# A decoder layer on eight cores: cross keys stacked by transfers through memory, and wider evictions

### Which function is being tuned?

```python
# x, ctx: (16, 256, 256) float32; 16 heads of 16 features; hidden 768
x = layernorm(x + self_attention(x, causal) @ w_o)              # scores / 16
q, k, v = x @ Wq.T + bq, ctx @ Wk.T + bk, ctx @ Wv.T + bv
x = layernorm(x + softmax(q @ k.T / 4) @ v @ Wo.T + bo)         # per head
x = layernorm(x + (silu(x @ wg.T) * (x @ wu.T)) @ wd.T)         # int weights / 127
```

### Which lines change?

The cross key stacks are no longer made by PE. ACT evicts the projected keys with their bias to `raw_ck` (`raw`), POOL makes the high (`high`) and the low part (`project`), SP writes both to memory (`spill`, two transfers of 256 KB) and reads them back into the stack (`fill`, six transfers of 128 KB, each to 16 partitions); the rows with the one are written once (`pad`). The fill waits for its whole spill. In SP's table the steps are `spill.ck0 fill.ck0 maxima.c0.0 spill.ck1 fill.ck1 maxima.c0.1`. The FFN weights come as gate, up and down, of 768 KB each: up is asked for behind the last maxima of s1, gate and down behind those of c1. Exponentials, causal masks, self projections, values, output and down evictions take both banks in one instruction. Products begin with the terms of the high parts before the low ones are ready. Roundings move between ACT, DVE and POOL, and all tables are in a new order.

```diff
+SPILLED = ['ck0', 'ck1']
+STACKED = {"q": (0, 0, 1), "k": (1, 0, 0)}
+TRANSFERS = {"pad": 2, "spill": 2, "fill": 6}
+ASKED_BEHIND = {"gate": ("c1", 1), "up": ("s1", 1), "down": ("c1", 1)}
...
+                if kind == "spill":
+                    for m in range(DK):
+                        for wait in ended(sp, "pool", ("project", what, m)):
+                            sp.wait_ge(*wait)
+                    for part, t in enumerate(projected[what[1]]):
+                        sp.dma_start(spilled[what][part].rearrange("(m p) t -> p m t", p=P),
+                                     t[:, int(what[2])].bitcast(f32)).then_inc(sem[signal("sp", step)], 16)
+                if kind == "fill":
+                    for wait in ended(sp, "sp", ("spill", what, 0)):
+                        sp.wait_ge(*wait)
+                    for block_of, part in enumerate(STACKED[what[1]]):
+                        heads = spilled[what][part].rearrange("(n a f) t -> a f n t", a=2, f=HD)
+                        for at in range(2):
+                            first = at * SLOT + block_of * HD
+                            sp.dma_start(stacks[what[0:2]][first:first + HD, :, cols(int(what[2]))].bitcast(f32),
+                                         heads[at]).then_inc(sem[signal("sp", step)], 16)
...
                 if kind == "scores":
                     for side in ("q", "k"):
...
+                        if name in SPILLED:
+                            for wait in ended(pe, "sp", ("fill", name, 0)) + ended(pe, "sp", ("pad", name[0:2], 0)):
+                                pe.wait_ge(*wait)
...
+                if kind == "raw":
...
+                    nc.scalar.activation(raw_ck[:, int(what[2]), n, :], bank_of(step)[:, 0:SEQ], ACT.Identity,
+                                         bias=b_qk[:, at:at + 1]).then_inc(sem["raw"], 1)
...
-                    nc.scalar.activation(probs[:, slot, 0:width], bank_of(step)[:, 0:width], ACT.Exp,
+                    nc.scalar.activation(probs[:, slot:slot + 2, 0:width], two_banks(step)[:, :, 0:width], ACT.Exp,
...
+                        ins = nc.scalar.copy(projected_parts[0][:, :, int(what[1]), n, :], two_banks(step)[:, :, 0:SEQ])
...
                 if kind == "load":
-                    pool.wait_ge(sem["max_sent_s1_1"], 16)
-                    pool.dma_start(flat(gate_up), w_gate_up).then_inc(arrived["gate_up"], 16)
-                    pool.dma_start(flat(down_w), w_down).then_inc(arrived["down"], 16)
+                    pool.wait_ge(sem["max_sent_%s_%d" % ASKED_BEHIND[what]], 16)
+                    if what == "down":
+                        pool.dma_start(flat(down_w), w_down).then_inc(arrived["down"], 16)
+                    else:
+                        at = ("gate", "up").index(what)
+                        pool.dma_start(gate_up[:, at].rearrange("p k f -> p (k f)"), w_gate_up[:, at]).then_inc(arrived[what], 16)
...
+                if kind == "high":
...
+                    nc.gpsimd.tensor_copy(projected["k"][0][:, int(what[2]), n, :], raw_ck[:, int(what[2]), n, :]).then_inc(sem["high_pool"], 1)
+                if kind == "project":
...
+                    nc.gpsimd.tensor_tensor(low, raw_ck[:, int(what[2]), n, :], high.bitcast(f32), ALU.subtract).then_inc(sem["drained_pool"], 1)
```

More of the change, by code:

```diff
@@ L50 @@
         project.s0.0@01 project2.s0.0 project.s0.1@23 project2.s0.1 stack.sq0.0@45 stack.sk0.0@67 project.s1.0@01
[L51 to L74, removed]
@@ L75 @@
-        chunk.1.3@34 down.0.4 chunk2.1.3.2 chunk.1.4@67 down.0.5 chunk.1.5@34 chunk2.1.4.5 down.1.0@15
-        down.1.1.2.3.4.5
+        stack.sq0.1@23 scores.s0.0@67 scores.s0.1@45 project2.s1.0 stack.sk0.1@23 scores.s0.2@67 project.s1.1@45
+        scores.s0.3@01 stack.sk1.0@23 scores.s0.4@67 project2.s1.1 scores.s0.5@01 maxima.s0.0@23 stack.sq1.0@67
+        scores.s0.6@23 scores.s0.7@01 value.sv.0@45 stack.sq1.1@67 exps.s0.0@23 value2.sv.0 exps.s0.1@01
+        scores.s1.0@67 exps.s0.2@23 scores.s1.1@45 exps.s0.3@01 scores.s1.2@67 stack.sk1.1@23 maxima.s0.1@45
@@ new lines @@
+        scores.s1.3@01 weigh.s0.0@6 weigh.s0.1 scores.s1.4@45 exps.s0.4@01 exps.s0.5@23 scores.s1.5@67 exps.s0.6@45
+        normalise.s0.0@01 exps.s0.7@23 scores.s1.6@67 scores.s1.7@45 turn.s0.0@01 weigh.s0.2@2 weigh.s0.3
+        maxima.s1.0@34 project.ck0.0@05 normalise.s0.1@67 project2.ck0.0 output.s0.0@12 turn.s0.1@34 maxima.s1.1@67
+        output.s0.1 exps.s1.0@34 output.s0.2 exps.s1.1@67 output.s0.3 value.sv.1@34 exps.s1.2@56 value2.sv.1
+        exps.s1.3@01 exps.s1.4@56 weigh.s1.0@7 transpose.x1.0@23 transpose.x1.1@01 exps.s1.5@45 weigh.s1.1
@@ new lines @@
+        exps.s1.6@01 project.cq0.0@26 exps.s1.7@34 project2.cq0.0 normalise.s1.0@01 weigh.s1.2@5 stack.cq0.0@37
+        weigh.s1.3 scores.c0.0@01 turn.s1.0@34 stack.cq0.1@27 normalise.s1.1@56 output.s1.0@34 scores.c0.1@01
+        output.s1.1 turn.s1.1@56 project.ck1.0@27 scores.c0.2@56 project2.ck1.0 scores.c0.3@01 output.s1.2.3
+        value.cv.0@56 maxima.c0.0@01 scores.c0.4@23 value2.cv.0 transpose.x1.3@01 transpose.x1.2@45 scores.c0.5@67
+        scores.c0.6@23 project.cq1.0@45 exps.c0.0@01 project2.cq1.0 exps.c0.1@23 scores.c0.7@67 exps.c0.2@01
@@ new lines @@
+        stack.cq1.0@45 stack.cq1.1@23 maxima.c0.1@67 exps.c0.3@01 scores.c1.0@45 weigh.c0.0@6 scores.c1.1@01
+        scores.c1.2@23 exps.c0.4@45 weigh.c0.1 scores.c1.3@01 exps.c0.5@45 exps.c0.6@67 normalise.c0.0@23
+        scores.c1.4@45 exps.c0.7@01 scores.c1.5@23 weigh.c0.2@6 maxima.c1.0@01 scores.c1.6@45 weigh.c0.3
+        scores.c1.7@23 turn.c0.0@01 value.cv.1@45 exps.c1.0@67 normalise.c0.1@01 value2.cv.1 maxima.c1.1@23
+        exps.c1.1@67 output.c0.0@01 turn.c0.1@23 exps.c1.2@45 output.c0.1 exps.c1.3@67 output.c0.2 exps.c1.4@23
@@ L77 @@
+        chunk2.1.2.3 down.0.4 chunk.1.4@01 down.0.5 chunk.1.5@67 chunk2.1.4.5 down.1.0@45 down.1.1.2.3.4.5
 """,
     "act": """
[L79 to L92, removed]
+        round.sq1.0 project.s0.0.1 stack.sq0.0 stack.sk0.1 stack.sq0.1.3 round.ctx1.0 project.s1.0 stack.sk0.3.2
@@ new lines @@
+        stack.sk1.1.0 project.s1.1 maxima.s0.0 stack.sq1.0.1.2 exps.s0.0.1.2.3 maxima.s0.1 stack.sk1.2.3 round.cv.0
+        unweigh.s0.0 exps.s0.4.5.6.7 unweigh.s0.1 maxima.s1.0 raw.ck0.0 turn.s0.1 maxima.s1.1 raw.ck0.1 exps.s1.0.1.2
+        value.sv.1 exps.s1.3.4 transpose.x1.1.0 exps.s1.5.6.7 project.cq0.0.1 stack.cq0.1 unweigh.s1.1 turn.s1.0
+        stack.cq0.2.3 turn.s1.1 raw.ck1.0.1 maxima.c0.0 transpose.x1.2.3 exps.c0.0 project.cq1.1.0 exps.c0.1.2
+        stack.cq1.1 maxima.c0.1 exps.c0.3 stack.cq1.2 exps.c0.4 unweigh.c0.0 exps.c0.5.6.7 maxima.c1.0 unweigh.c0.1
@@ L93 @@
+        exps.c1.0 maxima.c1.1 exps.c1.1.2.3.4.5.6.7 unweigh.c1.1 transpose.x2.1.0 table.silu.0 gate.0.0 split.0.0
+        gate.0.1 split.0.1 gate.0.2.3.4 split.0.2 transpose.x2.3.2 split.0.4 gate.0.5 split.0.3 gate.1.0 split.0.5
+        split.1.0 gate.1.1.2 split.1.1 gate.1.3 split.1.2.3 gate.1.4.5 split.1.4.5
 """,
     "dve": """
-        const.clear.0.1 roundlo.x0.0 roundlo.sk0.0 roundlo.x1.0 project.sk0.0 project.sq0.0 const.copies.0
-        project.sq0.1 project.sk0.1 stack.sq0.0 stack.sk0.0 stack.sq0.2 project.sq1.0 scores.s0.0.1 project.sk1.0
@@ L97 @@
[L97 to L106, removed]
@@ new lines @@
+        const.pad.0 round.ck.0 round.ctx0.0 exps.s0.0.1.2.3 round.cq.0 exps.s0.4.5.6.7 roundlo.cv.0 roundlo.ctx1.0
+        high.ck0.0 project.ck0.0 high.ck0.1 exps.s1.0 project.ck0.1 exps.s1.1 stats.s0.0.1 exps.s1.2.3.4 residual.x1.1
+        exps.s1.5 load.up.0 exps.s1.7.6 residual.x1.0 high.ck1.0.1 project.ck1.0.1 stats.s1.1.0 load.gate.0
+        residual.x1.2 stats.c0.0.1 residual.x1.3 load.down.0 stats.c1.1.0 splitlo.0.1.5 splitlo.1.2.1.3 stats.y0.1
+        splitlo.1.4 stats.y0.0 stats.y1.1.0
@@ L116 @@
 """,
     "sp": """
-        maxima.s0.0.1 maxima.s1.0.1 maxima.c0.0.1 maxima.c1.0.1 store.y0.0.1 store.y1.0.1
+        maxima.s0.0.1 maxima.s1.0.1 pad.ck.0 spill.ck0.0 fill.ck0.0 maxima.c0.0 spill.ck1.0 fill.ck1.0 maxima.c0.1
+        maxima.c1.0.1 store.y0.1.0 store.y1.1.0
 """,
@@ L179, in signal @@
     if engine == "sp":
-        return "max_sent_%s_%d" % (what, n) if kind == "maxima" else "stored"
+        return {"maxima": "max_sent_%s_%d" % (what, n), "spill": "spilled_" + what, "fill": "filled_" + what, "pad": "padded"}.get(kind, "stored")
     if kind == "norm":
@@ L378, in made_for @@
             kind, what, n = step
-            if kind == "project":
+            if kind in ("project", "raw"):
                 _, group, m = owner(step)
@@ L447, in _ @@
                                  max_t[:, n, :].bitcast(f32)).then_inc(sem[signal("sp", step)], 16)
+                if kind == "pad":
+                    for wait in ended(sp, "pool", ("const", "pad", 0)):
+                        sp.wait_ge(*wait)
+                    for at in range(2):
+                        rows = slice(at * SLOT + MAX_ROW, (at + 1) * SLOT)
```

(126 more changed lines are left out.)

136 lines of the change are left out of this document (80 added, 56 removed).

### What did one profiled run look like?

How to read it: one execution, slowest core, us unless ns; L and a number is a source line. 1 busy time by engine, 2 the same in 40 slices (tenths; PEclk the granted TensorE clock), 3 DMA queues, 4 the chain that set the end, 5 groups by cost and what they waited for, 6 DMA issues and landing times.

```text
span 117.2 us, 3454 instructions; the slowest of 8 cores (116.2 to 117.2 us)
## 1 busy us (share of the span) xinstructions
PE 102.4 (87%) x1419; PEld 82.8 (71%) x1419; DVE 89.2 (76%) x189; ACT 74.5 (64%) x168; POOL 41.8 (36%) x81
## 2 busy tenths in 40 slices
PE   6978977989999979999978889799999997999900
PEld 2357967969678859668777675558756996999900
DVE  4406999999897688489898999995298479656891
ACT  4437882996852498953488697967987537347400
POOL 2736019446891058990040000000044028005821
PEclk9999999999999999999999999999999999999995
DMA  2889970000000000099600000000000000000022
GB/s 76 195 197 319 317 243 4 8 0 3 6 3 3 8 3 3 6 281 294 236 3 0 6 0 3 0 8 0 8 0 0 6 0 0 6 0 3 3 90 90
DMA packets 3792, 7.11 MB, mean 61 GB/s; under 512 B 512, under 2 KB 2112, under 8 KB 3648
## 3 DMA queue, kind: packets, MB, share of 16 engines
q1 hardware_dynamic: 3488, 4.53, 13.1%
q0 software_dynamic: 288, 2.36, 6.2%
HBM read 6.29 MB, written 0.52 MB: 58 GB/s over the span
## 4 chain that ended last, share of the span: by engine, by line
PE 56%; DVE 21%; ACT 7%; issue 4%; POOL 4%; DMA 4%; SPq 1%; POOLq 1%
PE psum L507 17%; PE psum L673 11%; DVE neg_max L927 8%; PE psum L725 5%; PE psum L516 4%; PE psum L616 4%; PE psum L596 4%; ACT probs L818 4%; DMA probs<-halves_dram 4%; PE psum L652 3%; PE psum L739 3%; PE psum L655 2%; DVE r L999 2%; DVE bn L986 1%; POOL rstd_y L1069 1%
## 5 line engine op out<-in xcount | busy, mean ns | idle before, releaser
L927 DVE TENSOR_REDUCE neg_max<-psum 128x6 f32<-128x768 f32 (+1 forms) x32 | 34.0, 1087 | 1.1 <-PE psum L616 0.5
L818 ACT ACTIVATE probs<-psum 128x384 f32<-128x384 f32 (+1 forms) x64 | 30.8, 547 | 3.8 <-PE psum L655 2.9
L1069 POOL TENSOR_TENSOR rstd_x<-spread_x,half 128x1 f32<-128x1 f32 x8 | 4.9, 613 | 39.9 <-DVE spread_x L988 39.9
L1079 POOL TENSOR_SCALAR_AFFINE_SELECT probs<-probs 128x256 f32<-128x256 f32 x32 | 12.6, 422 | 5.4 <-ACT probs L818 5.3
L1073 POOL TENSOR_TENSOR stack_ck<-hidden,stack_q 128x256 fp32r<-128x256 f32 x7 | 5.1, 735 | 14.0 <-ACT stack_q L833 13.9
L507 PE MATMUL psum<-w_whole,o_turned 64*128 64x256 f32 x64 | 9.9, 390 | 0.1
L829 ACT ACTIVATE x_in<-psum 128x256 f32<-128x256 f32 x12 | 4.4, 385 | 7.5 <-PE psum L725 4.1
L616 PE MATMUL psum<-stack_ck,stack_q 64*128 64x256 f32 x64 | 7.3, 310 | 1.3 <-ACT stack_q L755 0.6
L673 PE MATMUL psum<-probs,values_cv 128*32 128x256 f32 x128 | 8.4, 384 | 0.0
L968 DVE TENSOR_TENSOR hidden<-x_in,psum 128x256 f32<-128x256 f32 x12 | 4.8, 417 | 3.4 <-ACT x_in L829 3.4
L616 PEld LDWEIGHTS psum<-stack_ck,stack_q 64*128 64x128 f32 x64 | 4.8, 185 | 3.4 <-issue 1.6
(11 more groups left out here) (144 smaller groups left out, 300.9 us busy)
## 6 DMA issues: line engine op xcount, KB each, us to landing
gate_up<-gate_up_dram POOLq DMA_DIRECT2D x1, 1536.0 KB, 8.8
down_w<-down_dram POOLq DMA_DIRECT2D x1, 768.0 KB, 11.4
o_un<-x_turned_dram SPq DMA_DIRECT2D x2, 256.0 KB, 4.2
probs<-halves_dram SPq DMA_DIRECT2D x4, 128.0 KB, 3.8
r<-ctx_turned_dram SPq DMA_DIRECT2D x2, 256.0 KB, 7.4
x<-blocks_dram SPq DMA_DIRECT2D x2, 256.0 KB, 8.2
x_in<-x_dram SPq DMA_DIRECT2D x1, 512.0 KB, 9.5
w_whole<-blocks_dram SPq DMA_DIRECT2D x2, 256.0 KB, 9.0
```

The costliest lines, as they stand in the source:

```text
L818: nc.scalar.activation(probs[:, slot, 0:width], bank_of(step)[:, 0:width], ACT.Exp, scale=CROSS_SCALE if what[0] == "c" else SELF_SCALE).t ...
L927: nc.vector.tensor_reduce(of_both, two_banks(step)[:, :, 0:(512 if what[0] == "c" else 3 * P)] .rearrange("p i (t k) -> p i t k", t=blocks ...
L1069: nc.gpsimd.tensor_tensor(rstds[which][:, t:t + 1], spread[which][:, t:t + 1], half[:], ALU.pow).then_inc(sem["rstd"], 1)
L1079: nc.gpsimd.affine_select(out=on_diagonal, in_=on_diagonal, compare_op=ALU.is_ge, fill=0.0, base=0, pattern=[[0, 2], [1, P]], channel_mult ...
```

### What were the times without the change?

| what | value |
|---|---|
| time, median of 3 (lowest to highest) | 120.08 us (118.67 to 121.68) |
| the profiled execution's own time; its span | 118.88 us; 117.2 us |
| busy PE, DVE, ACT, POOL | 102.4, 89.2, 74.5, 41.8 us |
| 52 to 62 us: PE, DVE, ACT busy | 9.32, 9.38, 4.97 us |
| 62 to 72 us: PE, DVE, ACT busy | 8.76, 9.58, 8.05 us |
| 72 to 84 us: PE, DVE, ACT busy | 11.02, 9.02, 9.90 us |
| 84 to 100 us: PE, DVE, ACT busy | 15.37, 11.70, 10.96 us |
| 112 us to the end: PE, DVE busy | 0.00, 2.48 us |
| granted PE clock up to 112 us | 1.00 |
| issue of one transfer of maxima on SP | 496 ns |
| eviction of 128x512: ACT cast, DVE cast; of 128x256: DVE projected_k_lo | 588, 684; 480 ns |

### Did it help?

The edit cost 9.9% of the run time.

The changed kernel takes 131.11 us (130.67 to 131.81, 4 runs) where the kernel before took 119.68 us in the same session: 1.0986 times as long, with a 95% interval of 1.0919 to 1.1052. It is slower by some 11.4 us; 115.3 us was forecast. Some executions of every kernel here come out some per cent longer, with a lower granted clock on several cores; the ratios and intervals leave them out.

What follows compares the result with a forecast made beforehand. PE was taken as the bound, busy 102.4 of 117.2 us, with DVE beside it at the cross scores. 4.4 + 1.5 - 1, about 5 us off 120.08, gave 115.3 us, 8 times in 10 between 112.5 and 119.

Steps and rivals of the forecast that it cites:

- For ck0 there is ample time: Cross key stack of c0, spilled and filled through memory: claimed to have ample time, with no stall charged.
- the chain of 14 to 15 us: ck1's path to its stack: about 1 us ACT, 3 POOL, spill 4 to 5, fill 4 plus six issues of 0.5 us.
- the 14.4 us of the prediction: Time in the kernel before between ck1's last projection and the first scores of c1, as the prediction read it.
- the stall: PE's wait for ck1's stack before the first scores of c1, charged at 1 us.
- the room of 13 us: Time from ck1's last projection to c1's first scores after the change, put at perhaps 13 us.
- The danger named as strongest: Slow reads into 16 partitions each hold up c1's scores and SP's queued maxima by 6 us; time stays near 121 us.
- The gain: Whole kernel: 4.4 us of PE work plus 1.5 us of waits, less 1 us stall, about 5 us off 120.08.
- 4.4 us of selection products: PE's four cross key stacks taken out: half of 4.7 + 4.2 us of key selections, about 4.4 us.
- 1.5 us of scattered waits: Fewer evictions, wide exponentials, merged evictions and high parts first take 1 to 2 of PE's roughly 7 us of scattered waits.
- The wide exponentials: ACT's 64 exponentials of 547 ns become 32 of double width: 4 to 6 us less of ACT, mostly off the path.

### Why was the prediction wrong?

The kernel with key stacks through memory takes 131.1 us, 1.0986 times as long as before, because PE waits 8.26 us for the stack of c0 and 2.24 us for that of c1, and because TensorE's granted clock falls behind these waits. With the same traffic made early (it carried split weights that were ready, in place of the split keys), so that PE waits for none of it, and nothing else of the change undone, the kernel took 117.4 us and its span was 115.6 in place of 129.3 us. Of the 13.7 us between them, 8.26 + 2.24 = 10.5 us are the waits; 3.2 us are left. With the chain of transfers as it was and PE multiplying zeros in the waits, the kernel took 127.7 us: 3.4 us for the clock, by a separate run.

Point by point:

- **"For ck0 there is ample time" was the step that failed.** The prediction charged nothing for ck0, with no row behind it; only ck1's room was read. The kernel before shows ck0's room just as plainly, in PE's timeline: the last product of its projection and the first scores of c0,

```profile
38.68 0.41 PE L507 MATMUL psum<-turned_ctx_lo,w_hi 64*128 64x256 f32 x4
...
50.44 0.45 PE L616 MATMUL psum<-stack_ck,stack_q 64*128 64x256 f32 x4
```

  that is 11.35 us, less than the chain of 14 to 15 us that the prediction itself had added up. By the same two marks ck1 had 13.4 us; the 14.4 us of the prediction count from the start of that projection's first products. The changed kernel gave ck0 12.8 us and needed 21.1.
- **The chain's length was right where it was alone; the stall was undercharged.** 14 to 15 us were estimated from the last projection of ck1 to its scores, and 15.2 were measured; the room of 13 us was 12.9. The lower ends of the prediction's own terms (1 + 3 + 4 + 4 + 6 x 0.5 us) add up to 15 us, which is a stall of 2 us, where 1 us was charged; 2.24 came. Left out was the traffic beside ck0's chain: 512 KB of constant rows issued 2 us ahead of the spill, and 768 KB of up weights during it. With the first issued about ten microseconds earlier and the second much later, the spill went from 8.1 to 3.5 us, the wait from 8.26 to 2.63 us and the time to between 123.4 and 126.2 us (six executions). So of ck0's wait 5.6 us went with that traffic, and 2.6 us remained with the chain undisturbed in a room too short for it.
- **That a wait costs more than its length was left out altogether.** PE's granted clock was 1.00 in the kernel before up to 112 us; in the changed kernel it was 0.66, 0.83, 0.83 and 0.83 in the four stretches of ten microseconds from 50 us on. It fell behind a wait of another cause too: with the chain early but both pieces read back ahead of the row maxima of s1, PE waited 4.29 us for these maxima, and the clock was 0.66 from 40 to 50 us. The Trainium skill, TensorE: Matmul & The Clock Gate, section What's actually happening, tells of two clock states only, 1.2 and 2.4 GHz, so a mean of 0.83 would be a stretch spent partly in each. The trace agrees: from 72.3 to 73.1 us groups of four products of one shape started 0.42 us apart, and from 73.8 us on 0.23 us apart. With products of zeros in the wait the same stretch behind it showed 0.99, and that a run shows.
- **The danger named as strongest was of the right kind and too small.** It had slow reads hold up c1's scores, and the maxima behind them on SP, by 6 us, and the time at 121 us. The reads held up c1 by 2.24 us and c0, which it did not name, by 8.26 us, and the clock came on top. The maxima behind a fill on SP were not what PE waited for in the changed kernel.
- **The gain was oversized.** 5.9 us of gain were added up before the stall was taken off: 4.4 us of selection products and 1.5 us of scattered waits. Without waits for transfers the kernel is about 2.3 us faster than before (117.4 us in two executions, against a median of 119.7 us). The waits came as forecast: PE's idle time fell from 14.8 to 13.3 us. The 4.4 us did not, as PE's busy time is 102.3 us there and 102.4 before. They are half of two rows, one of the high and one of the low parts' products, and the two overlap, as the products of a stack alternate; a stack in the kernel before,

```profile
44.81 0.33 PE L596 MATMUL psum<-projected_k_hi,select 64*128 64x256 f32 x2
44.98 0.28 PE L596 MATMUL psum<-projected_k_lo,select 64*128 64x256 f32 x2
45.10 0.28 PE L596 MATMUL psum<-projected_k_hi,select 64*128 64x256 f32 x2
45.22 0.28 PE L596 MATMUL psum<-projected_k_lo,select 64*128 64x256 f32 x2
```

  held PE for 0.5 us. The windows view of this source line alone (busy PE, PEld, then clock, DMA share, GB/s), first in the kernel before, then in the one of 117.4 us:

```profile
0.00:120.00 120.00, 10.88 (x128) 8.78 (x128) 0.98 0.20 59
0.00:120.00 120.00, 7.98 (x96) 6.33 (x96) 0.97 0.34 85
```

  The four rows of the 128 products before add up to 17.9 us, but PE is busy with them for 10.88; with the 96 that are left it is busy for 7.98 us. So 2.9 us were saved in place of 4.4. Of that the fallen clock took some back: from 60 to 70 us it was 0.83, worth about 9.01 x 0.17 = 1.5 us by estimate, where it was 1.00 before, and the cores that kept 1.00 in the same execution spanned 113.3 to 114.6 us in place of 115.4 to 115.6. The two make 3.0 of the 3.6 us that are missing; the rest is open. The wide exponentials gave 3.0 us of ACT (30.8 to 27.8 us), not 4 to 6.

That the new order or the wide instructions made the kernel slower is not borne out: all of them are in the kernel of 117.4 us. What putting the stacks back on PE in this order would cost stays open: that kernel took 126.4 us, 5 us more than the forecast's upper end, with waits of 0.89, 0.89 and 1.17 us at the steps put in and a clock of 0.75 from 60 to 70 us, and these were not taken away one by one.

### What carries over to other kernels?

When work moves from an engine to transfers through memory, write down for every piece the time from its last input to its first use, in the old trace, and set the whole chain against each of them; here two pieces went through and the one whose room was not read cost the most. A saving of products that alternate with others is read from the busy time of the whole source line or from the timeline, not by adding up the rows of the groups. Add to the chain whatever else is issued on the DMA engines just ahead of it, and issue constants long before. A wait of TensorE for several microseconds can be paid twice, once as idle time and once in the clock behind it: here 10.5 us of waits and some 3.4 us of clock. For waits of 2 to 3 us no such cost was shown.

### What was not expected of the hardware?

- After a wait of 8.26 us the mean granted clock was 0.66 from 50 to 60 us and 0.83 from 60 to 70 us, though PE was busy for 8.71 us of the latter; 36 products of zeros in the wait kept it at 1.00 and 0.99, and with 9 more in the second wait they took 3.4 us off the kernel.
- Reading 768 KB back in six transfers of 16 partitions each took 7.9 to 9.1 us from the first issue to PE's start in the changed kernel and in the one with constants early, 2.7 to 3.0 us of which are the six issues; writing the 512 KB took 3.0 to 3.9 us with nothing beside it and 7.3 to 8.1 us behind two transfers of constants, all on the slowest core of each kernel.
- The clock can fall without a long wait: from 60 to 70 us it was 0.83 in the kernel of 117.4 us, where PE was busy for 9.01 us and its longest wait for another engine in that stretch was 0.58 us. It did so on three of the eight cores; the other five kept 1.00 with PE busy for 8.94 to 9.31 us.
